# Token mixture with its second-layer biases added on VectorE, transposes placed one unit earlier, and the memory stage's operands in another order

### What does this kernel compute?

```python
xs = _rmsnorm(x.reshape(B, out_len, D * K), norm_w)      # 2048 tokens of 1280
flat = xs.reshape(-1, D * K)
shared = gelu(flat @ sw1.T + sb1) @ sw2.T + sb2          # hidden 512, output 512
probs = softmax(flat @ router_w.T)                       # 4 experts
tw, ti = top_k(probs, 2)
tw = tw / (sum(tw) + 1e-6)
gates = zeros((T, 4)).at[arange(T)[:, None], ti].add(tw)
h = gelu(einsum('td,ehd->teh', flat, w1) + b1)
eo = einsum('teh,eoh->teo', h, w2) + b2
return shared + einsum('teo,te->to', eo, gates)
```

### What was edited?

The gated bias matmul, the transposes of the gates and the copy of their transpose are gone. VectorE adds the shared bias row, laid on all partitions, when it takes a block out of PSUM, and the expert's own bias row, which an indirect DMA gathers once per tile, when it takes a tile. The router's logits are transposed after chunk 2 of the first layer 1 and the selections counted after chunk 4 of the second. A tile's five transposes are placed one unit earlier. TensorE no longer waits for its own product after the last unit of a block or tile: who needs the slot waits for `l2_done` itself. The routing product waits for the low half of the last chunk only before its last chunk. In the memory stage the matmul operands are allocated first, in another order.

```diff
-    EVENT_AT = {1: (0, 1), 2: (2, 3), 3: (4,)}
+    def wait_unit(eng, n):
+        if n % HC < HC - 1:
+            eng.wait_ge(unit_used, n // HC * (HC - 1) + n % HC + 1)
+        elif n < NA:
+            eng.wait_ge(l2_done, (n // HC + 1) * BT)
+        else:
+            eng.wait_ge(l2_done, NBLK * BT + ((n - NA) // HC + 1) * BW)
+    EVENT_AT = {0: (0,), 1: (1, 2), 2: (3, 4)}
+    AFTER_1, AFTER_2 = {1: 1, 2: 3}, {0: 0, 1: 2, 2: 4}
...
+                def fetch_b2(j):
+                    if j >= 2:
+                        pool.wait_ge(y_ready, (j - 1) * BW)
+                    pool.indirect_dma_start(
+                        out=tile_b2[:, j % 2, :], out_offset=None, in_=a["b2"],
+                        in_offset=bass.IndirectOffsetOnAxis(ap=b2_at[:, j:j + 1], axis=0),
+                    ).then_inc(b2_loaded[j % 2], 16)
...
                 split_high(NA + 2)
+                scale_x(1)
                 for n in range(NA, NA + NB):
                     gelu(n)
-                    if m == 0 and j + 1 < NT:
-                        scale_x(j + 1)
+                    if m == HC - 1 and j + 2 < NT:
+                        scale_x(j + 2)
...
-                        dve.tensor_copy(h[:, b * BT + t, :], ps2[t][:]).then_inc(ps2_free, 1)
+                        dve.tensor_tensor(h[:, b * BT + t, :], ps2[t][:], shared_b2[:], ALU.add).then_inc(ps2_free, 1)
...
+                    dve.wait_ge(b2_loaded[j % 2], 16 * (j // 2 + 1))
-                        dve.tensor_copy(ybuf[:, j % 2, t, :], ps2[j % 2 * BW + t][:]).then_inc(y_ready, 1)
+                        dve.tensor_tensor(ybuf[:, j % 2, t, :], ps2[j % 2 * BW + t][:], tile_b2[:, j % 2, :], ALU.add).then_inc(y_ready, 1)
...
                     split_hid(b * HC)
-                    copy_gateT(b)
+                    positions(b)
                     split_hid(b * HC + 1)
-                    positions(b)
...
-                    pe.wait_ge(turn_free, e)
+                    pe.wait_ge(turn_free, e - 1)
                     for kc in range(PC):
+                        if kc == PC - 1:
+                            pe.wait_ge(turn_free, e)
...
-                    if m == HC - 1:
-                        pe.wait_ge(l2_done, (n // HC + 1) * BT if n < NA else NBLK * BT + ((n - NA) // HC + 1) * BW)
-                        pe.sem_inc(unit_used, 1)
-                    else:
+                    if m < HC - 1:
                         ins.then_inc(unit_used, 1)
...
-                    layer1(n)
-                    turn_logits(b)
-                    layer1(n + 1)
-                    turn_gates(b)
-                    count(b)
-                    layer1_done = n + 2
-                    biases(b)
+                    layer1(n, (2, turn_logits))
+                    layer1(n + 1, (4, count))
                     layer2(n)
...
                     layer1(n)
-                    if j + 1 < NT:
-                        for i in EVENT_AT.get(m, ()):
-                            turn_event(j + 1, i)
+                    if j + 1 < NT and m in AFTER_1:
+                        turn_event(j + 1, AFTER_1[m])
                     if n > NA:
                         layer2(n - 1)
+                    if j + 1 < NT and m in AFTER_2:
+                        turn_event(j + 1, AFTER_2[m])
...
# memory stage
         out_ps = [s.ps(f"out{i}", [P, D]) for i in range(BT)]
+        w = s.sb("w", [P, SLOTS, 2, WM], F32R)
+        xT = s.sb("xT", [P, 2, DC, BLK], F32R)
+        hidT = s.sb("hidT", [P, 2, 2, BLK], F32R)
+        wq = s.sb("wq", [P, 2, DC * P], F32R)
         stat = s.sb("stat", [P, BT, 6])
...
         xn = s.sb("xn", [P, TILES, D])
-        xT = s.sb("xT", [P, 2, DC, BLK], F32R)
-        wq = s.sb("wq", [P, 2, DC * P], F32R)
...
-        w = s.sb("w", [P, SLOTS, 2, WM], F32R)
...
-        hidT = s.sb("hidT", [P, 2, 2, BLK], F32R)
```

More of the change, by code:

```diff
@@ L256, in token_stage @@
     NB = NT * HC
-    TURNS = PC + 4
+    TURNS = PC + 3
     EVENTS = PC // 2
@@ L281, in token_stage @@
         router_hl = s.sb("router_hl", [P, 2, PC, EXPERTS], F32R)
-        b2 = s.sb("b2", [MLPS, D])
-        gateT = s.sb("gateT", [MLPS, BLK])
+        shared_b2 = s.sb("shared_b2", [P, D])
+        logits = s.sb("logits", [EXPERTS, BLK])
         logit_max = s.sb("logit_max", [P, BT])
@@ L291, in token_stage @@
         top_sum = s.sb("top_sum", [P, BT])
-        gate = s.sb("gate", [P, BT, MLPS])
+        gate = s.sb("gate", [P, BT, EXPERTS])
         tri = s.sb("tri", [P, P])
@@ L315, in token_stage @@
         expert = s.sb("expert", [P, NT])
+        b2_at = s.sb("b2_at", [P, NT], U32)
         before = s.sb("before", [P, NT])
@@ L326, in token_stage @@
         tile_no = marks[:, 2 * EXPERTS + BW + HC:]
-        logitT = gateT[0:EXPERTS, :]
+        logitT = logits[:]
+        tile_b2 = square[:, 0:2 * D].rearrange("p (s n) -> p s n", s=2)
         xs = x_in[:].rearrange("p (s t) c -> p s t c", s=2)
@@ L362, in token_stage @@
         gate_ready = s.sem("gate_ready")
-        bias_done = s.sem("bias_done")
+        b2_loaded = [s.sem(f"b2_loaded{i}") for i in range(2)]
         l2_done = s.sem("l2_done")
@@ L400, in event, with unit_before @@
             return NBLK * TURNS + j * EVENTS + i
-        def slot_before(n):
+        def wait_unit(eng, n):
[5 more added lines that the diff above has]
+                eng.wait_ge(l2_done, NBLK * BT + ((n - NA) // HC + 1) * BW)
+        def unit_before(n):
             u = n - NA
-            return (NA - HC + SLOT[u] + 1 if SLOT[u] < HC else NA) if u < SLOTS else n - SLOTS + 1
-        EVENT_AT = {1: (0, 1), 2: (2, 3), 3: (4,)}
+            return n - SLOTS if u >= SLOTS else NA - HC + SLOT[u] if SLOT[u] < HC else None
+        EVENT_AT = {0: (0,), 1: (1, 2), 2: (3, 4)}
+        AFTER_1, AFTER_2 = {1: 1, 2: 3}, {0: 0, 1: 2, 2: 4}
         with s.block() as block:
@@ L418, in _ @@
                 load_x(0)
-                for dst, src in ((norm_w, a["norm_w"]), (router, a["router"]), (b2, a["b2"]), (tri, a["tri"]),
+                for dst, src in ((norm_w, a["norm_w"]), (router, a["router"]), (shared_b2, a["b2"][EXPERTS].partition_broadcast(P)), (tri, a["tri"]),
                                  (ids, a["ids"]), (marks, a["marks"])):
@@ L487, in fetch_w @@
                     j, m = (n - NA) // HC, n % HC
-                    if SLOT[(n - NA) % SLOTS] == SLOTS - 1 and n - NA < SLOTS:
+                    if unit_before(n) is None:
                         pool.wait_ge(l1_done, NA)
-                    pool.wait_ge(unit_used, slot_before(n) if SLOT[(n - NA) % SLOTS] < SLOTS - 1 or n - NA >= SLOTS else 1)
+                    else:
+                        wait_unit(pool, unit_before(n))
                     pool.indirect_dma_start(
@@ L494, in fetch_w @@
                     ).then_inc(w_loaded[(n - NA) % SLOTS], 16)
-                pool.wait_ge(table_ready, 2)
+                def fetch_b2(j):
[5 more added lines that the diff above has]
+                    ).then_inc(b2_loaded[j % 2], 16)
+                pool.wait_ge(table_ready, 3)
                 pool.wait_ge(scattered, TILES * 2 * 16)
@@ L507, in _ @@
                     fetch_w(n)
+                    if m == 0:
+                        fetch_b2(j)
                     if m == 0 and j + 2 < NT:
@@ L600, in _ @@
             def _(dve):
-                dve.memset(gate[:, :, EXPERTS:], 1.0).then_inc(gate_step, 1)
                 dve.wait_ge(small_in, 96)
@@ L637, in gates @@
                 def gates(b):
-                    G = 1 + b * GATE_STEPS
+                    G = b * GATE_STEPS
                     E = b * TURNS + PC
@@ L678, in gates, with positions @@
                     chain(dve.reciprocal(top_sum[:], top_sum[:]))
-                    dve.tensor_tensor(gate[:, :, 0:EXPERTS], top[:], wide(top_sum[:]), ALU.mult).then_inc(gate_ready, 1)
-                def copy_gateT(b):
+                    dve.tensor_tensor(gate[:], top[:], wide(top_sum[:]), ALU.mult).then_inc(gate_ready, 1)
+                def positions(b):
                     E = b * TURNS + PC + 2
[L683 to L687, removed]
                     G = 2 + b * POS_STEPS
@@ L718, in positions @@
                     dve.tensor_copy(row[:, tiles, :], spot[:, tiles, :]).then_inc(row_ready, 1)
-                    chain(dve.tensor_tensor(high_gate[:], gate[:, :, 0:EXPERTS], is_high[:], ALU.mult))
-                    dve.tensor_tensor(low_gate[:], gate[:, :, 0:EXPERTS], high_gate[:], ALU.subtract).then_inc(table_step, 1)
+                    chain(dve.tensor_tensor(high_gate[:], gate[:], is_high[:], ALU.mult))
+                    dve.tensor_tensor(low_gate[:], gate[:], high_gate[:], ALU.subtract).then_inc(table_step, 1)
                     dve.wait_ge(table_step, 3 * b + 1)
@@ L751, in table @@
                                              op0=ALU.mult, op1=ALU.add).then_inc(table_ready, 1)
+                    dve.tensor_copy(b2_at[:], expert[:]).then_inc(table_ready, 1)
```

(24 more changed lines are left out.)

### What did one profiled run look like?

One profiled execution on the slowest core, in us unless ns is written; L12 is line 12 of the kernel. 1 busy time (PEld: TensorE's weight loads), 2 busy tenths in 40 slices (PEclk: granted clock), 3 DMA queues, 4 the chain that ended last, 5 costly groups with the idle time before them and its releaser, 6 DMA issues. The chain is left out here.

```text
span 2440.9 us, 37565 instructions
## 1 busy us (share of the span) xinstructions
PE 2200.6 (90%) x14710; PEld 1828.5 (75%) x14710; DVE 1470.1 (60%) x3044; ACT 910.6 (37%) x1476; POOL 489.4 (20%) x470
## 2 busy tenths in 40 slices
PE   6999899999995999968989999999599999968999
PEld 3666789888884888846877777788478888747777
DVE  4333467665764676564788888873465555474332
ACT  4222366665652434324444444432322222211221
POOL 0111433333323110010333333310000000053000
PEclk9999899999997999979999999999799999988999
DMA  3110467666655221012566666641311111040000
GB/s 153 44 44 1 159 219 255 227 244 212 251 185 183 84 63 46 2 45 88 208 229 233 247 216 235 226 171 41 121 46 39 32 32 33 17 134 26 18 18 18
DMA packets 79432, 295.53 MB, mean 121 GB/s; under 512 B 14485, under 2 KB 14997, under 8 KB 77978
## 3 DMA queue, kind: packets, MB, share of 16 engines
q0 software_dynamic: 39648, 172.72, 20.0%
q1 hardware_dynamic: 39610, 120.42, 14.7%
HBM read 266.25 MB, written 14.25 MB: 115 GB/s over the span
## 5 line engine op out<-in xcount | busy, mean ns | idle before, releaser
L74 PE MATMUL tok_ps<-tok_xT,tok_w 128*128 128x256 f32 (+1 forms) x770 | 239.2, 311 | 16.0 <-DVE tok_xT L630 11.5
L75 PE MATMUL tok_ps<-tok_xT,tok_w 128*128 128x256 f32 (+1 forms) x770 | 236.4, 307 | 0.0
L76 PE MATMUL tok_ps<-tok_xT,tok_w 128*128 128x256 f32 (+1 forms) x770 | 236.4, 307 | 0.0
L1618 POOL DMA_INDIRECT mem_found<-in_experts,mem_row x128 | 166.7, 1302 | 343.3 <-DVE h L1825 266.8
L74 PE MATMUL mem_gu<-mem_xT,mem_w 128*128 128x512 f32 x512 | 205.9, 402 | 14.9 <-ACT mem_act_out L1679 14.7
L76 PE MATMUL mem_gu<-mem_xT,mem_w 128*128 128x512 f32 x512 | 202.8, 396 | 0.0
L75 PE MATMUL mem_gu<-mem_xT,mem_w 128*128 128x512 f32 x512 | 202.6, 396 | 0.0
L74 PE MATMUL at_mm<-at_xT,at_w 128*128 128x256 f32 x640 | 198.0, 309 | 2.8 <-DVE at_xT L1260 1.4
L622 DVE TENSOR_TENSOR tok_w<-tok_landing,tok_w 128x1792 fp32r<-128x1792 f32 x65 | 131.4, 2025 | 103.5 <-ACT tok_w L538 103.5
L75 PE MATMUL at_mm<-at_xT,at_w 128*128 128x256 f32 x640 | 183.7, 287 | 0.0
L76 PE MATMUL at_mm<-at_xT,at_w 128*128 128x256 f32 x640 | 183.6, 287 | 0.0
(11 more groups left out here) (317 smaller groups left out, 5316.9 us busy)
## 6 DMA issues: line engine op xcount, KB each, us to landing
mem_raw<-in_w_mlp SPq DMA_DIRECT2D x64, 768.0 KB, 4.6
tok_x_in<-in_x SPq DMA_DIRECT2D x16, 640.0 KB, 5.7
at_raw<-in_w_at SPq DMA_DIRECT2D x10, 1024.0 KB, 5.1
ysort<-tok_ybuf SPq DMA_DIRECT2D x38, 256.0 KB, 2.7
at_sized<-in_w_ter SPq DMA_DIRECT2D x12, 704.0 KB, 4.1
ter_raw<-in_w_ter SPq DMA_DIRECT2D x33, 256.0 KB, 3.0
at_raw<-at_qT SPq DMA_DIRECT2D x128, 64.0 KB, 2.0
at_raw<-at_kT SPq DMA_DIRECT2D x64, 64.0 KB, 2.0
```

Of the source, the lines that this page charges most:

```text
L74: pe.matmul(out, left[0], right[0], start=start, stop=False)
L75: pe.matmul(out, left[0], right[1], start=False, stop=False)
L76: return pe.matmul(out, left[1], right[0], start=False, stop=stop)
L1618: pool.indirect_dma_start(out=found[:, slot, k, :], out_offset=None, in_=a["experts"][:, :], in_offset=bass.IndirectOffsetOnAxis(ap=row[:, ...
```

### What were the times without the change?

| what | value |
|---|---|
| time, median of 3 runs | 2442.14 us (2437.34 to 2443.64) |
| profiled execution | 2442.64 us, span 2440.9 us |
| TensorE busy | 2200.6 us, 90% |
| VectorE busy | 1470.1 us, 60% |
| ScalarE busy | 910.6 us, 37% |
| GpSimd busy | 489.4 us, 20% |
| token stage, last matmul starts | 740.72 us |
| 312 to 700 us (tiles): TensorE, VectorE, ScalarE busy | 367.67, 256.98, 238.47 us of 388; clock 0.99, DMA 0.67 |
| 1125 to 1710 us (memory stage): TensorE, VectorE busy | 557.28, 451.12 us of 585; clock 0.99 |
| gate transposes of a block (L886) | 0.60 us, x4 |
| weight split, high on ScalarE (L538), low on VectorE (L622) | 1700 ns, 2025 ns |
| tile transposes taken, ScalarE (L562), VectorE (L630) | 473 ns, 477 ns |
| copy of a tile's output (L795), 128x512 | 683 ns |
| VectorE operation on PSUM and SBUF, 128x512 (L1845) | 686 ns |
| indirect DMA on GpSimd (L491) | 977 ns |

### Did it help?

The kernel now needs 2.6% less time.

The changed kernel takes 2378.51 us, median of 4 runs (2376.95 to 2381.88), against 2442.89 us before (2437.34 to 2444.07): the ratio is 0.9743, 95% interval 0.9724 to 0.9761, so 64.4 us less. The profiled execution has a span of 2380.1 us against 2440.9 us.

A forecast was written before the change was run, and what follows sets the result against it. TensorE was taken to set the pace in tiles and memory stage. Blocks' bias work 18, clock 5, tile boundaries 22 and memory stage 5 sum to 50 us, so 2392 us, 8 times in 10 between 2374 and 2416.

The forecast's parts named there:

- The blocks: Token-stage blocks: bias products, gate transposes and waits for their copy leave TensorE's queue, 18 us; lowered clock behind, 5 us counted.
- 5 us of clock: Behind each block's bias product the granted clock is 0.57 for 4 us, costing 1.7 us; up to 7 us return, 5 counted.
- the suspicion that the thin product lowers the clock: Blocks: if the thin bias product is what lowers the granted clock behind it, up to 7 us come back.
- The tiles: Tile boundaries: TensorE's waits for the next tile's last transposes and its own product nearly vanish, with drain: 25 us, 22 counted.
- 5.8 us of drain: Tile boundaries: about 0.16 us of pipeline drain at each of 36 waits, part of the 25 us.
- The first part: Tile boundaries: TensorE's 18.5 us wait for the next tile's last transposes, 14.1 us in 18 tiles after the first, nearly vanishes.
- The second part: Tile boundaries: TensorE's 5.5 us wait for its own product nearly vanishes.
- The memory stage: Twelve gate-and-up matmuls take 2.80 us, equal down matmuls 2.73; if placement is why, 1536 gain 9 us; 5 counted.
- the doubt: Memory stage: whether placement is the reason and the new order removes it; so 5 us counted of 9 us.
- The additions: Bias additions cost VectorE nothing (686 ns against a copy's 683); GpSimd has room for 19 more gathers.
- The slower outcome: Tiles: earlier transposes find PSUM banks held, stalling TensorE 1 us at two thirds of 90 events: about 2474 us; slower, chance 0.02.

### Why was the prediction right, and where its terms were mis-sized?

The main cause of the 64.4 us is the token stage, where TensorE sets the pace: 32.6 us came from its blocks and 32.3 us from its tiles. Both are time that TensorE spent on a bias product, in waits at fixed places, or at half clock behind these.

**The time.** 2392 us was forecast, between 2374 and 2416; 2378.5 us was measured, near the fast end. The direction and the engine were right; the forecast gain of 50 us was 14 us short, because the terms of the blocks and of the tiles were both too small. In the pair of traces the parts come to 68.2 us, and the stages behind them, unchanged, took 7.3 us more.

**The blocks: 23 us forecast, 32.6 us measured.** The forecast had the bias product (14.8 us), the gate transposes and the waits for their copy (18 us in all), and 5 us of clock, of at most 7. Put back alone, a product of 5 rows made the kernel 19.8 us slower, and the clock behind it was 0.68 or 0.69 in three of four blocks; the same product with 128 rows made it 11.0 us slower, and the clock stayed at 1.00. Up to the first tile the two cost 14.7 and 10.9 us. So the suspicion that the thin product lowers the clock was right. The term was mis-sized because a second place was left out. Ahead of each block's routing product TensorE waited 1.56 us, and now waits 0.42 us in the later blocks (6.3 us in all, now 2.0 us). Behind that wait the clock was 0.62 to 0.66 for about 5 us in three blocks, 1.7 us each. With the wait of 1.56 us put back, two of four blocks had such a fall, and the time up to the first tile grew by 6.6 us. Those are 4.3 us of wait and 5.1 us of clock, and they close the gap to within 1 us: 18 + 6.8 + 4.3 + 5.1 = 34.2 us, less 0.9 us that the wait for the first tile's rows grew. The granted clock went from 2.4 to 1.2 GHz and back in each of these falls; "TensorE: Matmul & The Clock Gate" of the Trainium skill says in "What's actually happening" that it is set by how busy the array has recently been. With that the trace agrees where the clock fell behind a wait; it also fell behind a product of 5 rows with no wait beside it.

**The tiles: 22 us forecast, 32.3 us measured.** The forecast took 14.1 us for the wait for the next tile's last transposes, 5.5 us for TensorE's wait for its own product, and 5.8 us of drain at the 36 waits (the first matmul behind a wait overlaps none before it). The first part was right in kind and is nearly everything: with the transposes put back in their old units the tiles took 37.6 us more and the kernel 32.0 us more. Its size was read wrong: the forecast took the longest wait, 4.4 us, for the first tile's, but that one is 1.93 us, and 16.6 us stood at the 18 boundaries behind it. The second part was wrong as a separate term. Put back in the changed kernel (together with the longer routing wait, which lies in the blocks), the wait for its own product cost 3.2 us in the tiles; with late transposes, leaving it out gains next to nothing, since the wait for VectorE grows from 18.5 to 24.7 us in its place. As we read it, ScalarE and VectorE go on with the next tile's transposes while TensorE waits for its own product, so the second wait only begins where the first ends, and only moving the start of the transposes shortens both. The forecast had no clock here either: it rose from 0.92 to 0.93 in the first 100 us of the tiles and from 0.97 to 1.00 in the fourth, 4 us. Waits fell from 24.0 to 2.6 us (21.4 us), the drain is 5.8 us by the forecast's own estimate (0.16 us each), and with the clock that is 31 of the 32.3 us.

Some 7 of these 31 us are one stall of the kernel before, its start and duration in us, with the idle time ahead of it in brackets:

```profile
593.03 1.70 ACT L538 ACTIVATE tok_w<-tok_landing 128x1792 fp32r<-128x1792 f32 x1 [4.72 <-DMA tok_landing<-in_w_units,tok_w_at]
...
598.39 0.55 PE L74 MATMUL tok_ps<-tok_xT 128*128 128x256 f32 x1 [4.44 <-DVE tok_xT L630]
```

ScalarE waited for a gather of weights that landed late, the rounding of the transposes stood behind it, TensorE waited 4.44 us, and the one fall of the clock in the fourth stretch of 100 us stands here. The other 17 boundaries waited 0.53 to 1.44 us each. Without this stall the tiles' gain would be about 25 us, by our estimate from these numbers, and the forecast of 22 us close to it. Whether the old schedule makes such a stall more likely, one trace cannot say.

**The memory stage: 5 us forecast, 3.3 us measured.** That placement sets the spacing of the gate-and-up matmuls, and that the down matmuls' spacing shows what it can give, was right: they went from 2.80 to 2.72 us for twelve, and back to 2.80 us with the old order, with which the stage took 3.5 us more. The forecast halved 9 us because it doubted the placement; the doubt belonged to what the stage would give. TensorE's busy time fell by 9.8 us, but its waits in the stage grew: for ScalarE from 14.7 to 17.7 us, for VectorE's product from 0.2 to 3.6 us. Here TensorE is busy 557 of 585 us and still not alone in setting the pace, and a busy share did not tell that.

**The additions: nothing forecast.** VectorE's addition costs 683 ns, as the copy did. For the 19 gathers of the bias rows, no cost is shown. In the changed kernel the weights' gathers land after 7.1 us (median) instead of 5.4, the stores of the tiles after 6.2 instead of 2.7, and ScalarE waits 65.9 instead of 35.8 us for weights. But with the bias gathers and the transposes in their old units the weights land after 5.6 us and the stores after 3.0 us, and without the gathers there after 5.4 and 2.7 us. So most of the longer landings come with the faster schedule of the tiles; how it does that was not tried. Leaving the gathers out, with late transposes, made the tiles 6.4 us shorter on one pair of traces, no more than one stall makes. In the changed kernel's profiled execution TensorE waits for hardly any of it (0.7 us in two waits). In those of the kernels with a bias product put back it waits 4.13 and 6.02 us once, where ScalarE had waited 7.34 and 9.23 us for a gather of weights.

**The slower outcome** that was named, transposes that find their PSUM banks held, did not come: the waits ahead of a tile's transposes for VectorE are 2.2 us in 2 waits, before and after, all ahead of the first tile.

### What carries over to other kernels?

When an engine waits twice in a row while another works on what it needs, count the waits as one term: here, with the shorter one left out, the other grew by as much, and the gain came from starting the other's work earlier. Look at the granted clock behind short waits and behind matmuls with few rows; where it fell in this kernel, that cost 1.7 us beside their own length. Find the longest wait of a row in the timeline before you say which tile it belongs to, and see if it comes back at the others. A faster matmul is worth what the stage gives, and with VectorE at 451 us of 585 it gave a third.

### What was not expected of the hardware?

- A float32 product of 5 rows by 512 columns, four matmuls in 3.69 us without a wait, left the clock at 0.68 in the next 4 us in three of four blocks; one of 128 rows in the same 3.6 us left it at 1.00 in all four. The two kernels differ in the rows alone.
- The same 1.56 us wait lowered the clock in some blocks and not in others, in one execution, with TensorE busy 1.53 of the 4 us ahead of it both ways.
- Two orders of the same buffers gave 128x512 matmuls 0.233 or 0.227 us of spacing (2.80 and 2.72 us for twelve). "TensorE: Matmul & The Clock Gate" of the Trainium skill says in "Step-by-step: what each phase is for" that loading the next weights doesn't take read bandwidth from the running matmul; the runs show only that the place of the operands mattered, and not which read it was.
- Single stalls stand in the tiles of some executions: 4.44 us at 598 us in the kernel before, 4.13 us and 6.02 us at 410 and 453 us in the kernels with a bias product of 5 and of 128 rows put back, none in the changed kernel's trace. Each stands behind a gather of weights that landed late (ScalarE had waited 4.72, 7.34 and 9.23 us for it). With the clock behind them they make two traces of equal tiles differ by some 7 us (438.4 and 437.7 against 430.5 us). Why these gathers were late was not looked for.
